# Layer-norm work of one attention layer issued twelve half-steps earlier

## The chip, the cores and the metric

The kernel runs on one core of a Trainium2 chip. Its time is the device time of one execution in microseconds (us), and the median of several executions is compared. A core has five engines that work through their own instruction queues in order and meet only at semaphores: TensorE (PE, matrix products; PEld is its weight load), VectorE (DVE), ScalarE (ACT), GpSimd (POOL) and SyncE (SP, which here only issues transfers).

## The reference

Four layers follow one another on a stream `x` of 8 batches by 512 tokens by 128 features. Each layer normalizes `x`, computes a mixing branch and a gate from the normalized rows, and adds their product:

```python
xn = _layernorm(x, axis=-1)
s = _L2_attn_ref(xn, L2_attn_Wq, L2_attn_Wk, L2_attn_Wv, L2_attn_Wo)
g = _silu(_L2_ffn_ref(xn, L2_ffn_gate_w, L2_ffn_gate_b, L2_ffn_expert_w, L2_ffn_expert_b))
x = x + s * g
```

The change concerns the third layer alone, shown above. `_L2_attn_ref` is softmax attention with 16 query heads of 8 features, 4 key and value heads and rotary embeddings. `_L2_ffn_ref` is a gate over 8 experts of which the two with the largest logits count. `_layernorm` is `(x - mean) / sqrt(var + 1e-5)` over the 128 features of a token.

## The kernel before, in words

The attention layer is laid out in half-steps. A loop variable `h` runs from `H0` to `H1`, and each engine has its own function (`attention_pe`, `attention_act`, `attention_dve`, `attention_pool`, `attention_sp`) that walks the same `h` and issues what that engine does in it. A batch `b` occupies 32 half-steps. A half-step does two tiles of scores (128 queries by 512 keys) of the batch that is being scanned for its row maxima, and two tiles of another set of scores, `LEAD` (17) half-steps behind, that go through the exponential. For the first kind PE multiplies into one of three banks and DVE takes the maximum of each row (line 1134, tile `qmax`). For the second kind PE multiplies, ACT takes the exponential (line 1080, tile `ex`), and in every second half-step PE multiplies four of these tiles by the values (`ex,VA`). PE may issue a pair of score tiles only once DVE has read the bank three tiles back.

Everything else of a batch is hung on these half-steps by an offset: `batch_at(h, off)` answers with `b` at `h = 32 b - 17 + off`. Offsets 32 apart therefore meet in the same half-step, for neighbouring batches. The order of the code within one `h`, and the order of the half-steps, is the order of each engine's queue; when an instruction really runs is set by its semaphores.

The chain that the change touches belongs to the batch that comes next. DVE takes the statistics of four 128 x 128 tiles (`bn_stats`, line 173, tile `st_l`, offset -26) and aggregates them (`bn_aggr`, line 178, tile `mv_l`, -25). POOL adds the epsilon and takes the inverse root (`variance` and `rootinv`, lines 188 and 191, tile `rstd_l`, -24). DVE writes the normalized rows (`normed`, line 95, tile `xn_l`, four instructions, -23). PE transposes these rows through the shared bank `misc` (line 195, offset -22), ACT copies them to `XNT`, and the projections to queries, keys, values and router logits follow at offsets -21 to -6.

POOL's other work in a batch is: four multiplications of the spread gate by `XNT` (line 1241, tile `ST`, offsets 8, 11, 14 and 17), three multiplications of expert weights by scales for the next layer (line 1199, tiles `wv`, `w`, `w1`, offsets 10, 13 and 19), the finishing of queries (lines 1215 to 1221, offset -17) and of keys (lines 1225 to 1234, offset -12), and the product of the attention output with the reciprocal denominators of an earlier batch (line 1248, tile `ao_l`, offset 65). That product waits for a transfer that follows DVE's reciprocal (line 1181, offset 58). SP brings in the spread gates at offsets 4 to 11. The eight-expert products on PE (`l_w,ST`) stand at offsets 21, 23, 27 and 29, and the output projection at 67.

Modulo 32, the chain of batch `b + 1` stands at half-steps 6 to 9 of batch `b`, the first gate multiplication at 8.

Of the kernel before, what the change touches and what calls it, by code (L numbers as in the profile page):

```python
# [78 lines left out]
def build(nc, a, out):  # L79
# [91 lines left out]
    def bn_stats(w, b):  # L171
        for q in range(NQ):
            last = V.bn_stats(w["st"][:, q, :], X[:, b * NQ + q, :])  # L173
        return last

    def bn_aggr(w):
        for q in range(NQ):
            last = V.bn_aggr(w["mv"][:, q, :], w["st"][:, q, :])
        return last

    def normed(w, b):
        for q in range(NQ):
            last = ts(w["xn"][:, q, :], X[:, b * NQ + q, :],
                      w["mv"][:, q, 0:1], w["rstd"][:, 1, q:q + 1], ALU.subtract, ALU.mult)
        return last

    def variance(w):
        return G.tensor_scalar(w["rstd"][:, 0, :], w["mv"][:, :, 1], LN_EPS, None, ALU.add)

    def rootinv(w):  # L190
        return G.tensor_tensor(w["rstd"][:, 1, :], w["rstd"][:, 0, :], expo[:], ALU.pow)
# [759 lines left out]
    LEAD = 17  # L951
    HALF = 32
    TILES = HALF * 2
    NH, NTILE = HALF * NB, TILES * NB
    H0, H1 = -LEAD - 26, NH + LEAD + 20
    OFF = {"xnT": -22, "q": -21, "qs": -19, "k": -17, "ks": -14, "lg": -12, "v": -6, "gT": -1, "m0": 9, "m1": 17,
           "f0": 21, "f1": 23, "m2": 25, "f2": 27, "f3": 29, "m3": 33, "wo": LEAD + 50}
    LATE = ("q", "qs", "k", "ks", "f0", "f1", "f2", "f3")
# [3 lines left out]
    def batch_at(h, off):  # L962
        b, rest = divmod(h + LEAD - off, HALF)
        return b if rest == 0 and 0 <= b < NB else None
# [157 lines left out]
    def attention_dve():  # L1122
# [7 lines left out]
        for h in range(H0, H1):  # L1130
            for j in pair_at(h + LEAD):
                b, r, q, g = j // TILES, j // 16 % 4, j // 4 % 4, j % 4
                V.wait_ge(sc_sem, j + 1)
                V.tensor_reduce(qmax[:, b % 2, r, 4 * g + q:4 * g + q + 1], sc_bank[j % 3][:], AX_X, ALU.max  # L1134
                                ).then_inc(mx_sem, 1)
            if (b := batch_at(h, -26)) is not None:
                bn_stats(wl, b).then_inc(*dve3.one("stats"))
            if (b := batch_at(h, -25)) is not None:
                V.wait_ge(*dve3.at("stats", b))
                bn_aggr(wl).then_inc(*dve3.one("aggr"))  # L1140
            if (b := batch_at(h, -23)) is not None:
                V.wait_ge(*pool3.at("rstd", b))
                normed(wl, b).then_inc(*dve3.one("xn"))
            if (b := misc_at(h, "q")) is not None:
# [48 lines left out]
    def attention_pool():  # L1193
        G.memset(QS[0][:].bitcast(F32), 0.0).then_inc(qs_zero, 1)
        for h in range(H0, H1):
            for k in scales_at(h, (10, 13, 19)):
                wt, n, e = SCALES[k]
                G.wait_ge(sc_load[k % 2], 32 * (k // 2 + 1))
                G.tensor_tensor(wt[:, e, :], wt[:, e, :], scb[:, k % 2, :], ALU.mult).then_inc(sc_done, 1)
            if (b := batch_at(h, -24)) is not None:  # L1200
                G.wait_ge(*dve3.at("aggr", b))
                variance(wl).then_inc(*pool3.one("var"))
                G.wait_ge(*pool3.at("var", b))
                rootinv(wl).then_inc(*pool3.one("rstd"))
                if b == 0:
                    for k in range(2):
                        last = G.memset(VA[k][:], 0.0)
                    last.then_inc(va_zero, 1)
                    G.wait_ge(va_zero, 1)
                    for k in range(2):  # L1210
                        last = G.memset(VA[k][:, :, :, HD:HD + 1], 1.0)
                    last.then_inc(va_ready, 1)
# [101 lines left out]
    attention_pe()  # L1314
    attention_act()
    attention_dve()
    attention_pool()
    attention_sp()
    ph2.close()
# [626 lines left out]
```

## Time and profile before

| what | value |
|---|---|
| median of 3 runs | 1677.52 us (1672.52 to 1680.57) |
| the profiled execution | 1682.32 us, its span 1681.0 us |
| mean granted TensorE clock in it | 0.796 of full speed |
| busy in the span | PE 1242.1 us, DVE 954.3 us, ACT 737.0 us, POOL 492.6 us |
| attention layer | about 476 to 1125 us of the span |
| chain that ended last, by engine | PE 60%, DVE 17%, POOL 8%, issue 7% |

The busy shares are averages over four layers that are limited by different engines. The chain that ended last is followed back from the last instruction and names what was waited for at each step. The views by time list instructions with their start, their duration, how many of a kind were merged, and in brackets how long the engine idled before them and what released it. Granted clock 1.00 stands for 2.4 GHz and 0.50 for 1.2 GHz; values between are means of a stretch.

### The profile page before, as it was taken

How to read it: one execution, taken by the hardware profiler on the slowest of the kernel's cores; microseconds unless marked ns; L12 is line 12 of the kernel's file. 1: busy time of each engine (PE TensorE's matmuls, PEld its weight loads, DVE VectorE, ACT ScalarE, POOL GpSimd, SP SyncE). 2: the span in 40 equal slices, each digit the busy share in tenths (PEclk: the TensorE clock that was granted, in tenths of full speed). 3: DMA queues.
4: the chain of work that ended last, by engine and by line, in shares of the span. 5: the costliest groups of instructions: out<-in, count | busy, mean ns of one | idle time of the engine just before them, and what ended most of it. 6: DMA issues, size and time to landing. Idle time of an engine off the chain costs nothing.

```text
span 1681.0 us, 22222 instructions
## 1 busy us (share of the span) xinstructions
PE 1242.1 (74%) x6242; PEld 669.2 (40%) x6242; DVE 954.3 (57%) x2500; ACT 737.0 (44%) x1911; POOL 492.6 (29%) x469
## 2 busy tenths in 40 slices
PE   5203999996944878779787797837668998888980
PEld 3101777673321424325242342415124554544550
DVE  5643777548356687876878876427344243534224
ACT  4443666541310556555555566614023344343343
POOL 1274444304032241423315233003761121111120
PEclk7555999956955778878787896857569999999995
DMA  9311222221013133222232322000110010000005
GB/s 343 112 53 48 59 58 58 64 78 50 1 37 96 21 99 88 54 96 35 92 68 72 104 35 90 15 17 9 53 49 24 23 29 24 26 26 26 22 22 153
DMA packets 74069, 102.07 MB, mean 61 GB/s; under 512 B 15353, under 2 KB 52770, under 8 KB 73506
## 3 DMA queue, kind: packets, MB, share of 16 engines
q1 hardware_dynamic: 63602, 80.08, 17.4%
q0 software_dynamic: 9344, 20.07, 3.6%
q8 instruction: 58, 0.95, 0.2%
q10 hardware_dynamic: 1008, 0.51, 0.1%
q14 instruction: 57, 0.47, 0.1%
HBM read 71.25 MB, written 30.29 MB: 60 GB/s over the span
## 4 chain that ended last, share of the span: by engine, by line
PE 60%; DVE 17%; POOL 8%; issue 7%; ACT 4%; DMA 3%; SPq 1%; ACTq 0%; DVEq 0%; POOLq 0%
PE bank L101 54%; DVE qmax L1134 5%; PE bank L195 5%; POOL x_scr L1760 4%; POOL x_scr L659 4%; DVE xn_l L95 3%; DMA yk<-y_scr 1%; DVE ub L98 1%; DVE X L92 1%; PE bank L1660 1%; DVE st_l L173 1%; DVE hT L634 1%; ACT ex L1080 1%; DVE XE L95 1%; ACT ST L530 1%
## 5 line engine op out<-in xcount | busy, mean ns | idle before, releaser
L1134 DVE TENSOR_REDUCE qmax<-bank 128x1 f32<-128x512 f32 x512 | 328.9, 684 | 136.8 <-PE bank L101 131.9
L1080 ACT ACTIVATE ex<-bank 128x512 f32<-128x512 f32 x512 | 277.7, 594 | 205.7 <-PE bank L101 204.3
L101 PE MATMUL bank<-QS,KS 32*128 32x512 f32 x512 | 149.8, 576 | 63.2 <-DVE qmax L1134 54.9
L101 PE MATMUL bank<-KS,QS 24*128 24x512 f32 x512 | 159.4, 589 | 15.7 <-DVE qmax L1134 10.2
L98 DVE SCALAR_TENSOR_TENSOR ub<-ST,decay,BXT 128x8 f32<-128x8 f32 x511 | 114.9, 225 | 97.9 <-ACT ST L530 79.3
L101 PE MATMUL bank<-ex,VA 128*32 128x512 f32 x1024 | 167.3, 732 | 0.0
L1765 POOL DMA_INDIRECT y_scr<-yb,di x72 | 70.2, 975 | 317.9 <-ACT yb L1722 313.2
L530 ACT ACTIVATE ST<-ub 128x8 f32<-128x8 f32 x512 | 106.0, 207 | 125.2 <-DVE ub L98 105.6
L101 PEld LDWEIGHTS bank<-QS,KS 32*128 32x128 f32 x512 | 57.5, 211 | 219.3 <-ACT ex L1080 206.8
L92 DVE TENSOR_TENSOR vy<-ge,bank 128x512 f32<-128x512 f32 x72 | 49.5, 687 | 140.4 <-PE bank L101 124.3
L664 POOL DMA_INDIRECT y_scr<-yb,di x72 | 68.7, 955 | 112.4 <-ACT yb L561 110.0
L101 PE MATMUL bank<-w,xT 128*128 x144 | 80.2, 639 | 17.2 <-ACT xT L1704 13.5
L490 PE MATMUL bank<-ident,xb 128*128 128x128 f32 x72 | 20.3, 282 | 91.7 <-DMA xb<-x_scr 91.7
L101 PE MATMUL bank<-w,vyT 128*128 x576 | 77.5, 278 | 6.8 <-ACT xT L1704 6.2
L1241 POOL TENSOR_TENSOR ST<-ST,XNT 128x1024 f32<-128x1024 f32 x32 | 75.4, 2355 | 15.0 <-DMA ST<-gate_d 15.0
L101 PE MATMUL bank<-WA,xT 128*128 x144 | 78.4, 627 | 1.3 <-ACT xT L566 0.8
L101 PE MATMUL bank<-WB,hT 128*128 x576 | 76.2, 275 | 1.2 <-DVE hT L634 1.1
L1760 POOL DMA_INDIRECT x_scr<-XE,slot x64 | 63.7, 995 | 40.5 <-issue 40.5
L101 PE MATMUL bank<-l_w,ST 128*128 128x128 f32 x512 | 75.1, 307 | 0.0
L659 POOL DMA_INDIRECT x_scr<-XE,slot x64 | 61.6, 963 | 46.0 <-DVE long_l L92 26.8
L101 PE MATMUL bank<-wv,xT 128*128 x144 | 74.3, 598 | 0.0
L101 PEld LDWEIGHTS bank<-w,vyT 128*128 128x128 f32 x576 | 70.8, 194 | 7.6 <-issue 7.6
(299 smaller groups left out, 2267.6 us busy)
## 6 DMA issues: line engine op xcount, KB each, us to landing
ST<-gate_d SPq DMA_DIRECT2D x32, 512.0 KB, 5.6
x_scr<-in_fill SPq DMA_DIRECT2D x2, 4680.0 KB, 19.1
xb<-x_scr SPq DMA_DIRECT2D x144, 65.0 KB
yk<-y_scr SPq DMA_DIRECT2D x16, 512.0 KB, 4.1
QS<-qhl SPq DMA_DIRECT2D x96, 64.0 KB
w<-in_l_w SPq DMA_DIRECT2D x16, 256.0 KB, 4.6
scb<-in_l_s SPq DMA_DIRECT2D x16, 256.0 KB, 5.8
y_scr<-yb,di POOLq DMA_INDIRECT x144
```

The costliest lines, as they stand in the source:

```text
L95: return V.tensor_scalar(o, x, s1, s2, op0, op1) if op1 is not None else V.tensor_scalar(o, x, s1, s2, op0)
L98: return V.scalar_tensor_tensor(out=o, in0=x, scalar=s, in1=y, op0=op0, op1=op1)
L101: return PE.matmul(o, l, r, start=start, stop=stop)
L195: last = PE.transpose(dst[:, q * P:(q + 1) * P], src(q), ident[:])
L530: A.activation(HT[:, t, :], ub[:], ACT.Tanh).then_inc(chain_h, 1)
L659: G.indirect_dma_start(x_scr0, bass.IndirectOffsetOnAxis(ap=slot0[:, k, i:i + 1], axis=0), XE0[:, i, :], None).then_inc(x0_sorted, 16)
L664: G.indirect_dma_start(y_scr0, bass.IndirectOffsetOnAxis(ap=di0[j % YR][:], axis=0), yb0[j % YR][:], None).then_inc(y0_out[j % YR], 16)
L1080: A.activation(ex[:, n % 8, :], se_bank[n % 3][:], ACT.Exp, scale=SM_SCALE).then_inc(ex_sem, 1)
L1134: V.tensor_reduce(qmax[:, b % 2, r, 4 * g + q:4 * g + q + 1], sc_bank[j % 3][:], AX_X, ALU.max).then_inc(mx_sem, 1)
L1241: G.tensor_tensor(own, own, XNT[:, b, q * P:(q + 1) * P].unsqueeze(1).to_broadcast([P, NE, P]), ALU.mult).then_inc(gated2, 1)
L1760: G.indirect_dma_start(x_scr, bass.IndirectOffsetOnAxis(ap=slot[:, k, i:i + 1], axis=0), XE[:, i, :], None).then_inc(x_sorted, 16)
L1765: G.indirect_dma_start(y_scr, bass.IndirectOffsetOnAxis(ap=di[j % YR][:], axis=0), yb[j % YR][:], None).then_inc(y_out[j % YR], 16)
```

## The change

Four offsets and the loop's start are changed. The statistics move from -26 to -38, the aggregation from -25 to -37, the variance and inverse root from -24 to -36 and the normalized rows from -23 to -35. `H0` is lowered by 12, so that the loop still reaches the first batch's statistics. No instruction is added, removed or reshaped, and the transposes stay at -22.

```diff
-    H0, H1 = -LEAD - 26, NH + LEAD + 20
+    H0, H1 = -LEAD - 38, NH + LEAD + 20
...
-            if (b := batch_at(h, -26)) is not None:
+            if (b := batch_at(h, -38)) is not None:
                 bn_stats(wl, b).then_inc(*dve3.one("stats"))
-            if (b := batch_at(h, -25)) is not None:
+            if (b := batch_at(h, -37)) is not None:
                 V.wait_ge(*dve3.at("stats", b))
                 bn_aggr(wl).then_inc(*dve3.one("aggr"))
-            if (b := batch_at(h, -23)) is not None:
+            if (b := batch_at(h, -35)) is not None:
                 V.wait_ge(*pool3.at("rstd", b))
                 normed(wl, b).then_inc(*dve3.one("xn"))
...
-            if (b := batch_at(h, -24)) is not None:
+            if (b := batch_at(h, -36)) is not None:
                 G.wait_ge(*dve3.at("aggr", b))
                 variance(wl).then_inc(*pool3.one("var"))
```

Modulo 32 the chain of the next batch now stands at half-steps 26 to 29. On DVE, before, in one batch from its reciprocal to the next batch's normalized rows (`x14` means fourteen maxima in a row):

```order
L1181 RECIPROCAL rc<-rc 128x64
L1134 TENSOR_REDUCE qmax<-bank 128x1 x14
L98 SCALAR_TENSOR_TENSOR th<-th,gt 128x512
L1134 TENSOR_REDUCE qmax<-bank 128x1 x4
L98 SCALAR_TENSOR_TENSOR th<-bank,th 128x512
L92 TENSOR_TENSOR X<-X,th 128x512
L1134 TENSOR_REDUCE qmax<-bank 128x1 x6
L173 BN_STATS st_l<-X 128x6 x4
L1134 TENSOR_REDUCE qmax<-bank 128x1 x2
L178 BN_AGGR mv_l<-st_l 128x2 x4
L1134 TENSOR_REDUCE qmax<-bank 128x1 x4
L95 TENSOR_SCALAR xn_l<-X,mv_l,rstd_l 128x128 x4
```

And now, on the same engine, from the statistics to the maxima ahead of the next batch's query product:

```order
L173 BN_STATS st_l<-X 128x6 x4
L1181 RECIPROCAL rc<-rc 128x64
L1134 TENSOR_REDUCE qmax<-bank 128x1 x2
L178 BN_AGGR mv_l<-st_l 128x2 x4
L1134 TENSOR_REDUCE qmax<-bank 128x1 x4
L95 TENSOR_SCALAR xn_l<-X,mv_l,rstd_l 128x128 x4
L1134 TENSOR_REDUCE qmax<-bank 128x1 x8
L98 SCALAR_TENSOR_TENSOR th<-th,gt 128x512
L1134 TENSOR_REDUCE qmax<-bank 128x1 x4
L98 SCALAR_TENSOR_TENSOR th<-bank,th 128x512
L92 TENSOR_TENSOR X<-X,th 128x512
L1134 TENSOR_REDUCE qmax<-bank 128x1 x18
```

The statistics now come ahead of the reciprocal instead of behind the update of `X`, and eighteen maxima in a row stand where the chain was.

On POOL, before, between the last key operation and the second gate multiplication:

```order
L1234 TENSOR_TENSOR KS<-k_0_l 128x512
L1248 TENSOR_TENSOR ao_l<-od_l,rb_l 128x512
L188 TENSOR_SCALAR rstd_l<-mv_l 128x4
L191 TENSOR_TENSOR rstd_l<-rstd_l,expo 128x4
L1241 TENSOR_TENSOR ST<-ST,XNT 128x1024
L1199 TENSOR_TENSOR wv<-wv,scb 128x512
L1241 TENSOR_TENSOR ST<-ST,XNT 128x1024
```

And now, on POOL at the same place:

```order
L1234 TENSOR_TENSOR KS<-k_0_l 128x512
L188 TENSOR_SCALAR rstd_l<-mv_l 128x4
L191 TENSOR_TENSOR rstd_l<-rstd_l,expo 128x4
L1248 TENSOR_TENSOR ao_l<-od_l,rb_l 128x512
L1241 TENSOR_TENSOR ST<-ST,XNT 128x1024
L1199 TENSOR_TENSOR wv<-wv,scb 128x512
L1241 TENSOR_TENSOR ST<-ST,XNT 128x1024
```

The variance and inverse root have passed the product `ao_l`, and the gate multiplications no longer stand behind them. PE, ACT and SP issue the same instructions in the same order as before.

## Rows read from the trace of the kernel before

**Rows 1.** The page, the chain that ended last, by line.

```profile
PE bank L101 54%; DVE qmax L1134 5%; PE bank L195 5%; POOL x_scr L1760 4%; POOL x_scr L659 4%; DVE xn_l L95 3%; DMA yk<-y_scr 1%; DVE ub L98 1%; DVE X L92 1%; PE bank L1660 1%; DVE st_l L173 1%; DVE hT L634 1%; ACT ex L1080 1%; DVE XE L95 1%; ACT ST L530 1%
```

**Rows 2.** That chain in order of time: start us, us, what.

```profile
528.33 5.62 DVE xn_l L95 x4
...
601.29 6.88 DVE xn_l L95 x4
...
959.15 6.87 DVE xn_l L95 x4
```

**Rows 3.** Tile `xn_l`, all its writers: duration ns min/median/max, first and last start us.

```profile
L95 DVE TENSOR_SCALAR xn_l<-X,mv_l,rstd_l x64: 314/344/2391, 384.0 to 963.6; 128x128 f32<-128x128 f32 x64
```

**Rows 4.** Instructions in order of time, half-steps 3 to 11 of one batch.

```profile
803.01 0.50 PE L101 MATMUL bank<-QS,KS 32*128 32x512 f32 x2 [0.29 <-DVE qmax L1134]
...
810.14 0.86 DVE L173 BATCH_NORM_STATS2 st_l<-X 128x6 f32<-128x128 f32 x4
...
811.73 0.79 PE L101 MATMUL bank<-QS,KS 32*128 32x512 f32 x2 [1.43 <-DVE qmax L1134]
...
812.56 0.23 POOL L188 TENSOR_SCALAR rstd_l<-mv_l 128x4 f32<-128x4 f32 x1 [17.68 <-DVE mv_l L178]
...
813.89 2.35 POOL L1241 TENSOR_TENSOR ST<-ST,XNT 128x1024 f32<-128x1024 f32 x1
...
816.43 6.94 DVE L95 TENSOR_SCALAR xn_l<-X,mv_l,rstd_l 128x128 f32<-128x128 f32 x4
...
820.96 2.34 POOL L1241 TENSOR_TENSOR ST<-ST,XNT 128x1024 f32<-128x1024 f32 x1
...
823.52 1.08 PE L195 MATMUL bank<-ident,xn_l 128*128 128x128 f32 x4 [4.79 <-DVE xn_l L95]
824.54 0.79 PE L101 MATMUL bank<-QS,KS 32*128 32x512 f32 x2
```

**Rows 5.** The same half-steps of the last batch, which has no next batch.

```profile
1013.68 0.49 PE L101 MATMUL bank<-QS,KS 32*128 32x512 f32 x2 [0.29 <-DVE qmax L1134]
...
1016.17 0.69 DVE L92 TENSOR_TENSOR X<-X,th 128x512 f32<-128x512 f32 x1
1016.58 2.49 POOL L1241 TENSOR_TENSOR ST<-ST,XNT 128x1024 f32<-128x1024 f32 x1 [10.22 <-DMA ST<-gate_d]
...
1019.02 0.78 PE L101 MATMUL bank<-QS,KS 32*128 32x512 f32 x2 [0.90 <-DVE qmax L1134]
...
1030.26 0.79 PE L101 MATMUL bank<-QS,KS 32*128 32x512 f32 x2
```

**Rows 6.** DVE and POOL in order of time, half-steps 26 to 30 of one batch.

```profile
643.11 0.54 DVE L1181 RECIPROCAL rc<-rc 128x64 f32<-128x64 f32 x1
644.28 1.29 DVE L1134 TENSOR_REDUCE qmax<-bank 128x1 f32<-128x512 f32 x2 [0.62 <-PE bank L101]
...
648.35 1.29 DVE L1134 TENSOR_REDUCE qmax<-bank 128x1 f32<-128x512 f32 x2 [0.21 <-PE bank L101]
649.82 1.27 POOL L1248 TENSOR_TENSOR ao_l<-od_l,rb_l 128x512 f32<-128x512 f32 x1 [16.01 <-DMA rb_l<-rec_d]
650.92 1.29 DVE L1134 TENSOR_REDUCE qmax<-bank 128x1 f32<-128x512 f32 x2 [1.28 <-PE bank L101]
```

**Rows 7.** Stretches: us, busy (x) PE PEld DVE ACT POOL, PEclk, DMA, GB/s.

```profile
1020.00:1048.00 28.00, 23.01 (x110) 5.34 (x102) 16.60 (x26) 14.96 (x30) 10.79 (x6) 0.50 0.21 73
741.45:816.52 75.07, 61.33 (x376) 28.34 (x372) 55.43 (x107) 40.09 (x81) 23.35 (x18) 0.77 0.27 69
890.45:959.15 68.70, 54.21 (x376) 23.60 (x372) 55.44 (x107) 40.07 (x81) 23.34 (x18) 0.86 0.30 76
601.29:959.15 357.86, 289.57 (x1864) 127.98 (x1860) 277.20 (x531) 200.42 (x405) 116.74 (x86) 0.81 0.28 73
```

**Rows 8.** DVE and POOL in order of time, ahead of the first scores.

```profile
502.06 1.36 DVE L92 TENSOR_TENSOR sel_l<-iota,ixf_l 128x32 f32<-128x32 f32 x2
502.09 1.29 POOL L1234 TENSOR_TENSOR KS<-k_l 128x512 fp32r<-128x512 f32 x1
```

## The prediction

> **What bounds the kernel now.** I read the chain that ended last first, because busy shares mix four layers. By line it is mostly PE's products, but the normalized rows of the attention layer, a small operation, hold 3% [rows 1]. In order of time they stand on the chain seven times, once for each batch but the first: 5.62 us at 528.33, then six times, between 601.29 and 959.15, 6.87 to 6.88 us [rows 2]. Over all 64 such instructions the median is 0.344 us [rows 3], so four of them are worth 1.38 us. The reader is to see that each group of four costs five times its work.
>
> The instructions in order of time say why. POOL idles 17.68 us because its queue stands at the variance, which waits for DVE's aggregates. Released at 812.56, it lets out everything queued behind: the first gate multiplication at 813.89, and two more with two scale multiplications between them without a pause, the last from 820.96 for 2.34 us [rows 4]. DVE starts its four instructions at 816.43 and needs 6.94 us, to 823.37, within a tenth of the end of that last multiplication (823.30). The group got through only as POOL's operations ended. Behind it in DVE's queue stand the maxima, and PE has three banks for them: it idled 4.79 us until the rows came, and issued the score pair of half-step 11 at 824.54. ACT, fed by PE, stood too. So in this place the wait of DVE for POOL ends last, for everybody.
>
> **The change part by part.** All removed waiting is in batches 1 to 7 (the first batch's rows run ahead of any gate).
>
> Batches 2 to 7, the place that is left. Nothing is saved in work; what goes is the wait and, from a stretch where DVE is behind, the work itself. The last batch is a control that the trace holds: no batch follows it, so the chain is absent there. Its score pairs of half-steps 3 and 11 start at 1013.68 and 1030.26, 16.58 us apart [rows 5]; in the batch shown with the chain they start at 803.01 and 824.54, 21.53 us apart [rows 4]. The control lacks the transposes, 1.08 us on PE [rows 4]. Lower bound of the saving: 21.53 - 16.58 - 1.08 = 3.87 us. The control is slow for another reason: its pairs go from 0.49 to 0.78 us at 1019.02, the granted clock having fallen to its lower level, while in the other batch the first slow pair is at 811.73, two half-steps later. The clock falls before the stall, so removing the stall need not keep it up. With that batch's own fall: 8.72 us from 803.01 to 811.73, then three half-steps at the control's low-clock rate, (1030.26 - 1019.02) / 5 = 2.25 us each, then the transposes: 8.72 + 6.74 + 1.08 = 16.54, and the saving is 5.0 us. Upper bound: all that DVE drops there was in the way, 6.94 + 0.86 = 7.8 us [rows 4]. I take 5.0, the batch's own clock, which also lies nearer to the control than to the upper end.
>
> Batches 2 to 7, the place that is new. DVE now takes the statistics (0.86 us) behind the maxima of half-step 26, where it idled 0.62 us after the reciprocal: 0.24 us late, with PE busy on an expert product and not waiting. The normalized rows come behind the maxima of half-step 29, which end at 649.64, into an idle time of 1.28 us [rows 6]: 1.38 us of work, 0.1 us late. But the product `ao_l` on POOL starts there too. It starts 6.71 us after the reciprocal does (643.11 to 649.82), so with the reciprocal 0.86 us later it would come at about 650.7, inside the rows' 649.64 to 651.02, and could hold one of the four for its 1.27 us. Lower end 0 (the gap takes it all), or even a little below if the later reciprocal smooths PE's stretch, which no row suggests; upper end 0.24 + 0.1 + 1.27 = 1.6 us. That product belongs to a batch three back, so batch 2 is free of it. I take 0.6: the late part is partly covered by the third bank.
>
> The wait that moved: POOL now stands at the variance before `ao_l`, waiting for aggregates of half-step 27. Behind it are only `ao_l`, whose transfer arrives later anyway, and gates not yet loaded. DVE's wait for the inverse root is unchanged, two half-steps behind the aggregates. SP's queue is the same; its scale loads wait for POOL's multiplications, which come earlier.
>
> Batch 1. It runs ahead of the first scores now, behind the keys of batch 0, where DVE is idle; its 5.62 us wait becomes 0 on the chain, of which 1.38 us was work. I count 5.62 - 1.38 = 4.2 us (up to 5.6).
>
> The gate multiplications start as their transfers land, about 5 us earlier. Under maxima, which read the banks, I cost that at nothing: in the stretch before, maxima ran beside them undelayed.
>
> Here a rule speaks against the change. A row shows a DVE operation with two inputs in SBUF held: two selections of 128 x 32 took 1.36 us while a 1.29 us POOL product ran [rows 8]. The Trainium skill, SBUF — State Buffer, section "SBUF: two separate sides", says that a DVE operation with two SBUF inputs also locks against a POOL operation that reads SBUF, for the whole instruction. The trace agrees with it. The freed gate multiplications come near such an operation, the update of `X`: in the control the update starts at 1016.17 and the first gate multiplication, released by its transfer, at 1016.58 [rows 5]. There DVE came 0.41 us first and lost nothing; it is a rival below.
>
> Sum: 6 x 5.0 + 4.2 - 6 x 0.6 = 30.6 us. The profiled execution took 1682.32 us (span 1681.0), which gives 1651.7. It lies 4.8 us above the median of the runs, 1677.52, inside their spread; from the median the forecast is 1646.9, say **1647 us**.
>
> **The rivals.**
> - The clock stays up through half-steps 6 to 10, now that DVE drops its work there: the upper saving, 6 x 7.8 + 4.2 - 3.6 = 47 us, 1630 us. For it: the fall comes where DVE held PE back. Against it: the control's clock fell without the chain, and earlier.
> - The update of `X` loses the race for the port in every batch: 6 x 2.35 us (one gate multiplication, rows 4) = 14 us back, 1661 us. Against it: the 0.41 us above, and both hang on the same half-step.
> - The change moves the collision rather than removing it: the rows meet `ao_l`, saving at its lower and cost at its upper bound: 6 x (3.87 - 1.6) + 4.2 = 18 us, 1660 us.
> - Slower: the low clock spreads. The stall had no part in lowering the clock, and without it low-clock stretches may last longer: the control kept 0.50 for 28 us with PE busy 23.01 of them, until denser products came [rows 7]. Two batches with the same instructions (376 on PE in each) show the price: 75.07 us at a mean clock of 0.77, 68.70 us at 0.86, so 6.4 us for 0.09. Each batch gains 5.0 - 0.6 = 4.4 us; with batch 1 the gain is gone when the mean falls from 0.81 to about 0.74. At 0.68 a batch pays 9.2 us: 6 x 4.8 - 4.2 = 25 us slower, 1702 us. Against it: in every middle batch the dense query and key products of half-steps 11 to 18 follow, and these stay.
>
> **How the numbers follow.** Forecast 71%, clock stays up 12%, race for the port 6%, moved collision 7%, slower 4%. The forecast's own range is 1635 to 1658: the chance of one or two batches more or fewer with the low clock in their expert products, 6.4 us each. The range goes from 1624 (all of the upper bounds, batch 1 at 5.6 and no cost at the new place: 1677.5 - 46.8 - 5.6 = 1625) to 1662, which takes in the two weaker gains. A change under 0.5%, 8.4 us, is about what a measurement of this kernel can't tell from none. Faster than that: 92%; within it 5% (the weaker gains with the clock against them); slower 3%.
>
> **What would show it.** In the changed profile the four instructions of `xn_l` should take 1.4 us, or up to 2.7 where `ao_l` runs beside them, and no longer stand on the chain; POOL's long idle time should end with a transfer and not with the aggregates; the pairs of half-steps 3 and 11 should lie 16 to 17.7 us apart; the granted clock should still fall near half-step 6 to 8 and return with the query products. The step is wrong if the rows still take over 4 us, if DVE's update of `X` takes over 2 us, or if the time between the maxima at half-steps 26 to 30 grows by over 2 us.

## The result

The changed kernel took 1621.62 us (median of 4 runs, 1614.95 to 1633.08) against 1679.05 us for the kernel before, measured beside it: 0.966 of the time, 95% interval 0.963 to 0.969. That is 57 us less, where 31 were forecast, and 2.4 us below the low end of the range. The profiled execution took 1617.6 us, its span is 1616.3. Executions of one kernel differ with the granted clock (the kernel before, over all its runs here: 1660 us at a mean of 0.81 to 1708 us at 0.78); the ratios leave out those more than 1.5% above the kernel's fastest, the medians and ranges do not.

The chain of the changed kernel by line no longer has the normalized rows, nor the statistics; in [rows 1] the rows held 3%:

```profile
PE bank L101 55%; DVE qmax L1134 5%; PE bank L195 5%; POOL x_scr L1760 4%; POOL x_scr L659 4%; DVE ub L98 1%; DMA yk<-y_scr 1%; DVE X L92 1%; ACT ex L1080 1%; PE bank L1660 1%; DVE q_l L92 1%; DVE hT L634 1%; ACT xT L1704 1%; DVE XE L95 1%; ACT ST L530 1%
```

Its `xn_l` tile in the attention layer (number of instructions, then shortest, median and longest in ns). The longest was 2391 ns in [rows 3]; the 998 ns here are an instruction of the first batch, ahead of any score:

```profile
L95 DVE TENSOR_SCALAR xn_l<-X,mv_l,rstd_l x32: 330/340/998, 486.6 to 888.3; 128x128 f32<-128x128 f32 x32
```

The instructions around the new place in one batch (the half-steps of [rows 6]). POOL now spends its wait for the aggregates in a stretch where nothing is queued that could run; the rows take 1.11 us for four; `ao_l` comes 0.24 us after their end:

```profile
758.67 0.86 DVE L173 BATCH_NORM_STATS2 st_l<-X 128x6 f32<-128x128 f32 x4
759.45 0.53 DVE L1181 RECIPROCAL rc<-rc 128x64 f32<-128x64 f32 x1
...
761.50 0.23 POOL L188 TENSOR_SCALAR rstd_l<-mv_l 128x4 f32<-128x4 f32 x1 [10.61 <-DVE mv_l L178]
...
765.10 1.11 DVE L95 TENSOR_SCALAR xn_l<-X,mv_l,rstd_l 128x128 f32<-128x128 f32 x4
766.45 1.28 POOL L1248 TENSOR_TENSOR ao_l<-od_l,rb_l 128x512 f32<-128x512 f32 x1 [3.59 <-DMA rb_l<-rec_d]
```

And the place that was left, half-steps 3 to 11 (those of [rows 4]), from the score pair at 773.85 to the one at 789.29:

```profile
773.85 0.50 PE L101 MATMUL bank<-QS,KS 32*128 32x512 f32 x2 [0.29 <-DVE qmax L1134]
...
776.33 0.69 DVE L92 TENSOR_TENSOR X<-X,th 128x512 f32<-128x512 f32 x1
...
777.29 2.36 POOL L1241 TENSOR_TENSOR ST<-ST,XNT 128x1024 f32<-128x1024 f32 x1 [9.56 <-DMA ST<-gate_d]
...
781.22 0.79 PE L101 MATMUL bank<-QS,KS 32*128 32x512 f32 x2
...
787.28 0.50 PE L101 MATMUL bank<-QS,KS 32*128 32x512 f32 x2 [0.62 <-DVE qmax L1134]
...
788.71 0.66 PE L195 MATMUL bank<-ident,xn_l 128*128 128x128 f32 x4
789.29 0.50 PE L101 MATMUL bank<-QS,KS 32*128 32x512 f32 x2
...
790.05 1.13 PE L101 MATMUL bank<-XNT,l_q 128*128 128x512 f32 x2 [0.25 <-ACT XNT L1090]
```

The two pairs lie 15.44 us apart; they were 21.53 apart in [rows 4]. The first slow pair (0.79 us) still comes at half-step 7 to 8, but the pairs are fast again at 787.28, before the transposes and 2.8 us before the first query product. The forecast had them slow until that product.

To follow this over all batches I cut each batch in two: from the start of the update of `X` to the start of the last key operation `KS` on POOL (half-steps 4 to 20, the place left lies in it), and from there to the next update of `X` (the expert products and the new place). The kernel before was profiled a second time, and the changed one too. The kernel before, second profile, `X` update to keys in batches 2 to 6 (stretch, length, busy time of PE, PEld, DVE, ACT and POOL with the number of instructions, granted clock, DMA share, GB/s):

```profile
657.40:696.46 39.06, 28.68 (x178) 10.22 (x170) 33.43 (x61) 21.13 (x41) 20.80 (x15) 0.83 0.35 97
723.17:764.78 41.61, 30.85 (x178) 10.56 (x170) 34.48 (x61) 21.12 (x41) 20.78 (x15) 0.75 0.34 91
791.50:833.15 41.65, 30.90 (x178) 10.55 (x170) 34.49 (x62) 21.13 (x41) 20.77 (x15) 0.75 0.33 91
859.87:901.62 41.75, 29.74 (x178) 10.40 (x170) 34.47 (x61) 21.13 (x41) 20.79 (x15) 0.80 0.34 89
928.35:970.29 41.94, 30.89 (x178) 10.57 (x170) 34.39 (x61) 21.11 (x41) 20.79 (x15) 0.76 0.32 91
```

The changed kernel, second profile, the same stretches:

```profile
643.09:674.74 31.65, 24.76 (x179) 9.34 (x171) 26.55 (x49) 20.94 (x41) 19.75 (x14) 1.00 0.44 119
701.47:736.60 35.13, 28.44 (x178) 10.22 (x170) 26.55 (x50) 21.10 (x41) 19.57 (x14) 0.85 0.39 108
763.32:801.80 38.48, 32.95 (x178) 11.01 (x170) 26.70 (x49) 21.12 (x41) 19.70 (x13) 0.73 0.36 98
828.52:865.94 37.42, 31.45 (x178) 10.68 (x170) 26.63 (x49) 21.13 (x41) 19.70 (x13) 0.77 0.37 99
892.67:927.84 35.17, 28.43 (x178) 10.19 (x170) 26.56 (x50) 21.06 (x41) 19.67 (x14) 0.85 0.41 108
```

The means are 41.20 and 35.57 us, 5.6 less (in the first profiles 42.19 and 35.38, 6.8 less). The rows also split the gain. At nearly the same clock (0.75 to 0.76 before, 0.73 to 0.77 after) the kernel before needs 41.6 to 41.9 us and the changed one 37.4 to 38.5: about 4 us are the stall itself. What is left, 1.6 to 2.8 us, goes with the clock, whose mean over these stretches rose from 0.78 (0.75 in the first profile) to 0.84.

### The profile page after: what moved, and what is told of

Its sections match the earlier page's. It is cut to its first block, busy times and chain, and to the rows that moved or that the text cites. A ratio compares the mean times of both kernels' runs of the same rounds, so it can differ in the third digit from the quotient of the medians.

```text
span 1616.3 us, 22222 instructions
## 1 busy us (share of the span) xinstructions
PE 1207.5 (75%) x6242; PEld 658.0 (41%) x6242; DVE 915.1 (57%) x2500; ACT 736.2 (46%) x1911; POOL 494.7 (31%) x469
## 4 chain that ended last, share of the span: by engine, by line
PE 61%; DVE 14%; POOL 9%; issue 7%; ACT 5%; DMA 3%; SPq 1%; ACTq 0%; DVEq 0%; POOLq 0%
PE bank L101 55%; DVE qmax L1134 5%; PE bank L195 5%; POOL x_scr L1760 4%; POOL x_scr L659 4%; DVE ub L98 1%; DMA yk<-y_scr 1%; DVE X L92 1%; ACT ex L1080 1%; PE bank L1660 1%; DVE q_l L92 1%; DVE hT L634 1%; ACT xT L1704 1%; DVE XE L95 1%; ACT ST L530 1%
## 5 line engine op out<-in xcount | busy, mean ns | idle before, releaser
L101 PE MATMUL bank<-QS,KS 32*128 32x512 f32 x512 | 140.1, 538 | 62.3 <-DVE qmax L1134 52.1
L101 PE MATMUL bank<-KS,QS 24*128 24x512 f32 x512 | 149.3, 551 | 15.3 <-DVE qmax L1134 9.8
L101 PE MATMUL bank<-ex,VA 128*32 128x512 f32 x1024 | 154.9, 681 | 0.0
L664 POOL DMA_INDIRECT y_scr<-yb,di x72 | 68.8, 956 | 112.3 <-ACT yb L561 110.0
L101 PE MATMUL bank<-w,vyT 128*128 x576 | 77.3, 278 | 6.8 <-ACT xT L1704 6.3
L659 POOL DMA_INDIRECT x_scr<-XE,slot x64 | 61.7, 964 | 46.0 <-DVE long_l L92 26.8
L101 PEld LDWEIGHTS bank<-WB,hT 128*128 128x128 f32 x576 | 70.0, 192 | 1.6 <-issue 1.6
```

The lines of the kernel that those rows point to most:

```text
L101: return PE.matmul(o, l, r, start=start, stop=stop)
L659: G.indirect_dma_start(x_scr0, bass.IndirectOffsetOnAxis(ap=slot0[:, k, i:i + 1], axis=0), XE0[:, i, :], None).then_inc(x0_sorted, 16)
L664: G.indirect_dma_start(y_scr0, bass.IndirectOffsetOnAxis(ap=di0[j % YR][:], axis=0), yb0[j % YR][:], None).then_inc(y0_out[j % YR], 16)
```

## The experiments

Twelve runs; each was timed beside the kernel before, whose medians in the three sets were 1685.4, 1680.0 and 1682.3 us. "X to KS" is the mean over batches 2 to 6 of the stretch above; it starts at the update of `X` also where POOL does it.

| kernel | median us (range) | ratio to before, 95% | longest `xn_l`, batches 2 to 7, us | X to KS, us |
|---|---|---|---|---|
| before, again | 1685.0 (1663.9-1696.6) | 0.999 (0.992-1.007) | 2.39 | 41.2 |
| changed, again | 1616.7 (1614.2-1624.0) | 0.966 (0.960-0.973) | 0.34 | 35.6 |
| rows back | 1635.3 (1629.3-1637.8) | 0.971 (0.964-0.978) | 2.38 | 37.5 |
| gates wait | 1628.4 (1626.1-1630.3) | 0.968 (0.961-0.974) | 0.34 | 35.9 |
| POOL beside rows | 1634.9 (1632.5-1640.1) | 0.971 (0.965-0.978) | 1.30 | 34.3 |
| DVE held 6.9 us | 1654.5 (1653.2-1664.4) | 0.985 (0.978-0.993) | 0.34 | 41.1 |
| early place | 1651.1 (1645.7-1655.2) | 0.986 (0.978-0.995) | 0.34 | 37.3 |
| PE kept busy | 1625.6 (1623.3-1626.8) | 0.971 (0.963-0.979) | 0.34 | 35.3 |
| X on POOL | 1597.8 (1594.7-1604.1) | 0.955 (0.949-0.961) | 0.34 | 32.7 |
| before, X on POOL | 1655.5 (1640.6-1657.3) | 0.987 (0.973-1.001) | 2.39 | 39.2 |
| X and gate on POOL | 1606.3 (1602.3-1608.0) | 0.960 (0.949-0.971) | 0.34 | 33.6 |
| DVE held 0.86 us | 1630.9 (1626.2-1636.0) | 0.976 (0.964-0.987) | 0.34 | 36.9 |

**Rows back.** The changed kernel with only the normalized rows returned to the old half-step; statistics and inverse root stay early.

```
-            if (b := batch_at(h, -35)) is not None:
+            if (b := batch_at(h, -23)) is not None:
                 V.wait_ge(*pool3.at("rstd", b))
```

> The changed kernel with the normalized rows alone put back to -23 (half-step 9); statistics, aggregates and inverse root stay early, so POOL no longer stands at the variance and its gates run as their transfers land. Lock theory (rows wait for POOL's multiplications as they end): the rows meet what is left of the gates, one or two of them, 2.4 to 4 us per batch instead of 6.9, and the time lies between the two kernels, 1632 to 1648 us. Rival, POOL's standing in its queue was the loss and the rows only a symptom: rows at 1.4 us wherever they stand, 1620 to 1630 us. Rival, the lead of twelve half-steps itself is what helps: near the kernel before, 1670 to 1680 us.

The groups took 4.12, 1.10, 1.11, 2.79, 1.54 and 1.30 us, less than the lock theory said in four of six; the time lies in its range. With POOL's wait gone, its multiplications follow their transfers and meet the rows only sometimes; no group came near 6.9 us without the wait that lets out several multiplications in a row.

**Gates wait.** The kernel before, its place unchanged, but POOL's first gate multiplication of a batch waits until the next batch's rows are done.

```
                 if (b := batch_at(h, (8, 11, 14, 17)[q])) is not None:
+                    if q == 0 and b + 1 < NB:
+                        G.wait_ge(*dve3.at("xn", b + 1))
                     G.wait_ge(gx_load[q], 16 * (b + 1))
```

> The kernel before, with one wait added: the first gate multiplication of a batch waits until the next batch's normalized rows are written, so no multiplication runs beside them; the chain stays at half-steps 6 to 9. Lock theory: the rows take 1.4 us, the low-clock stretch around them shrinks from 20 to about 10 us, and what is left against the changed kernel is the DVE work in that place, 0.86 + 0.37 + 1.38 = 2.6 us a batch: 1632 to 1645 us. Rival, the place itself (DVE work in a stretch where DVE is behind) is the main loss: 1655 us or more. Rival, later gates hold up the expert products: 1675 us or more.

In one batch of this kernel, in order of time, the rows stand in the old place with nothing beside them, 1.10 us instead of [rows 4]'s 6.94, and the multiplication behind them:

```profile
726.22 0.23 POOL L188 TENSOR_SCALAR rstd_l<-mv_l 128x4 f32<-128x4 f32 x1 [17.75 <-DVE mv_l L178]
...
730.09 1.10 DVE L95 TENSOR_SCALAR xn_l<-X,mv_l,rstd_l 128x128 f32<-128x128 f32 x4
731.28 2.35 POOL L1243 TENSOR_TENSOR ST<-ST,XNT 128x1024 f32<-128x1024 f32 x1 [3.70 <-DVE xn_l L95]
```

This is the cleanest test of the mechanism. POOL's 17.75-us wait is still there and so is all of DVE's work; only the overlap is gone, and that alone gave 57.0 us by the medians, of the 57 to 63 that the change gave in its two sets; the time is 3.6 us under the lock theory's range. The place in itself is worth what is left between the medians (1628.4 against 1621.6 and 1616.7), 7 to 12 us over the whole kernel. Two of its five stretches from the update of `X` to the keys, the shortest and the longest (columns as above):

```profile
656.67:691.00 34.33, 27.43 (x178) 9.68 (x170) 28.55 (x62) 21.05 (x41) 20.87 (x15) 0.90 0.38 108
718.44:755.85 37.41, 31.44 (x178) 10.60 (x171) 28.64 (x62) 21.14 (x41) 20.85 (x16) 0.77 0.35 101
```

DVE is busy 2.0 us longer in them than in the changed kernel (28.6 against 26.6 us), with the chain's work that stays here, and yet their mean is 35.9 against 35.6 us, at a clock of 0.83 against 0.84. So in these batches nearly all of the gain goes with the stall and not with the chain's own work.

**POOL beside rows.** The changed kernel with seven added POOL products of 128 x 448 (8.47 us, results unused) behind the inverse root in batches 2 to 7, so that the rows collide in the new place.

```
                 rootinv(wl).then_inc(*pool3.one("rstd"))
+                if b >= 2:
+                    for i in range(7):
+                        G.wait_ge(dm_sem, 7 * (b - 2) + i + 1)
+                        G.tensor_tensor(dm[:], cosq[:, 0, 0:448], cosq[:, 1, 0:448], ALU.mult).then_inc(dm_sem, 1)
```
(left out: the new tile and its semaphore, and at the start of POOL's function the zeroing of the tile and one wait)

> The changed kernel with seven POOL products of 128 x 448 on constants (about 1.1 us each, results unused) queued behind the inverse root of batches 2 to 7, so that they run while the rows are written at half-step 29. Lock theory: rows of these batches take 4 to 5 us again, and each batch loses 2.5 to 4 us (the gap of 1.3 us hides a part), 1640 to 1650 us, more if the clock falls too. Rival, what helped was taking the work out of the DVE-bound stretch: rows unchanged near 1.1 to 1.4 us or their stretching hidden, 1618 to 1628 us.

The two in order of time, in one batch of this kernel:

```profile
642.51 8.47 POOL L1212 TENSOR_TENSOR dm<-cosq 128x448 f32<-128x448 f32 x7
...
644.80 3.84 DVE L95 TENSOR_SCALAR xn_l<-X,mv_l,rstd_l 128x128 f32<-128x128 f32 x4
```

The group took 3.84 us, 2.73 more than in the changed kernel, and the stretch from the keys to the next update of `X` went from 26.7 to 29.7 us in five of six batches. So the new place is free for 1.1 us of rows because of its gap, and not for more. The time, 1634.9 us, lies between the two theories' ranges. The later stretch, from the update of `X` to the keys, was shorter than in the changed kernel (34.3 against 35.6 us), which takes part of the price back. In batch 2 the price was higher: keys to keys took 71.8 us, as in the kernel before and 10.6 more than in the changed kernel, although nothing stood in the old place. There the clock fell behind the held rows (the rows' own time, and what followed):

```profile
576.70:580.54 3.84, 2.32 (x21) 1.05 (x19) 3.84 (x6) 1.25 (x3) 3.53 (x5) 1.00 0.00 0
580.54:608.00 27.46, 22.66 (x106) 6.14 (x106) 17.16 (x28) 15.35 (x30) 11.69 (x7) 0.51 0.34 111
```

**DVE held 6.9 us.** The changed kernel with 32 statistics instructions (results unused) on DVE at half-step 9 of batches 1 to 6, where the rows used to be; no POOL involved.

```
+            if (b := batch_at(h, -23)) is not None and b >= 2:
...
+                for i in range(32):
+                    last = V.bn_stats(dm[:, i, :], ident[:])
```

> The changed kernel with 32 extra statistics instructions on a constant tile (about 0.215 us each, 6.9 us, results unused) on DVE at half-step 9 of batches 2 to 7: the old stall's length at the old place, without POOL. Clock theory (the stall itself lengthens the stretch at the lower clock, from about 10 to about 20 us, and so costs more than its length): 8 to 10 us a batch, 1670 to 1682 us, low stretches near 20 us again. Rival, the clock's gain was chance between two profiles: low stretches stay near 10 us plus the stall, the loss is 6 x 6.4 = 38 us or less, 1655 to 1662 us.

Two of its stretches from the update of `X` to the keys (columns as above):

```profile
648.17:688.05 39.88, 29.73 (x178) 10.47 (x171) 32.64 (x82) 21.13 (x41) 19.65 (x13) 0.83 0.34 96
714.77:755.93 41.16, 31.20 (x179) 10.72 (x171) 32.64 (x82) 21.14 (x41) 19.63 (x14) 0.75 0.31 92
```

The stretches look like those of the kernel before: 41 us at a clock of 0.75 in most. A hold of DVE without POOL brings back both the time of the stretch and the low clock, as the clock theory said of the clock. On the time that theory was wrong: each 6.9 us cost 5.5 us, not 8 to 10, and the kernel took 1654.5 us, half a us under the rival's range. So part of the hold lies in time in which DVE waits anyway.

**Changed, again.** No edit.

> The changed kernel once more, not altered. The first profile had a low-clock stretch of only 6.5 us in the last batch, where the kernel before, with the same instructions there, had 34 us. Theory (the gain of the place left is real, the last batch's clock is chance): the stretches near half-steps 6 to 10 of batches 1 to 6 are again 7 to 17 us long and never 20, X update to keys again 34 to 37.5 us per batch; the last batch may have either length, which moves the time by some 9 us; the time lies in 1612 to 1635. Rival (the whole clock pattern is chance, so the first profile was a lucky one): stretches of 20 us in some of the middle batches, 40 us or more from the X update to the keys there, and a median of 1640 or more.

The stretches are shown above: one batch ran at full clock, one at 0.73. Single stretches ran wider than the theory's 34 to 37.5 us (31.7 to 38.5), none reached the rival's 40, and the median agrees with the first (1616.7). From the last batch's keys to the second update of `X` behind them it took 89.2 us, as long as the kernel before (89.9 us in both its profiles); the 80.5 us of the changed kernel's first profile are therefore not owed to the change. Whether the kernel before can end as early is not shown.

**Before, again.** No edit.

> The kernel before once more, not altered, for a second profile. If the stall fixes what follows it, every middle batch again has rows of 6.9 us, about 20 us of low clock behind half-step 6, and 41.8 to 43.1 us from the X update to the keys. The low clock in the expert products (12.4 us above 26.7 per batch in the first profile, summed over six batches) and the last batch's 34 us of it are then chance, and may come out anywhere from 0 to 13 us and from 7 to 34 us. Rival: they too follow from the stall and come out as in the first profile, 12 us and 34 us. Time 1660 to 1693 in any case.

The rows stalled again (6.9 us in five batches, 6.1 in one), and the stretches took 39.1 to 41.9 us, a little under the 41.8 to 43.1 expected. The low clock in the expert products, which had cost the first profile 12.4 us, was absent (26.71 to 26.73 us from the keys to the update of `X` in all six batches), and the profiled execution took 1666.3 us instead of 1682.3; all runs of this kernel spread from 1660 to 1708. The last batch was slow again.

**Early place.** The changed kernel with the whole chain at half-steps 0 to 3, before the gate multiplications, but under maxima that leave DVE little time.

```
-            if (b := batch_at(h, -35)) is not None:
+            if (b := batch_at(h, -29)) is not None:
                 V.wait_ge(*pool3.at("rstd", b))
```
(statistics, aggregates and root likewise, from -38, -37, -36 to -32, -31, -30; `H0` follows)

> The chain stands at -32 to -29, half-steps 0 to 3 of a batch: POOL has no multiplication in its queue there, but DVE has maxima in every half-step and little idle time. Lock theory (only POOL beside the rows made the group slow): the four take 1.1 to 1.4 us, and the cost of the place is at most the chain's own work on DVE, 0.86 + 1.1 us in 6 batches, 12 us: 1620 to 1634. Rival (it is the place where DVE is short of time that costs, POOL or not): DVE's 2 us push the maxima back, PE stands and the low clock comes earlier and stays over 17 us: 40 us or more from the X update to the keys, 1640 to 1655.

One batch in order of time:

```profile
788.65 1.11 DVE L95 TENSOR_SCALAR xn_l<-X,mv_l,rstd_l 128x128 f32<-128x128 f32 x4
789.67 0.68 DVE L98 SCALAR_TENSOR_TENSOR th<-bank,th 128x512 f32<-128x512 f32 x1
790.06 2.34 POOL L1241 TENSOR_TENSOR ST<-ST,XNT 128x1024 f32<-128x1024 f32 x1 [2.72 <-DMA ST<-gate_d]
790.39 2.55 DVE L92 TENSOR_TENSOR X<-X,th 128x512 f32<-128x512 f32 x1
...
792.87 1.27 DVE L1134 TENSOR_REDUCE qmax<-bank 128x1 f32<-128x512 f32 x2
...
793.69 0.79 PE L101 MATMUL bank<-QS,KS 32*128 32x512 f32 x2 [3.79 <-DVE qmax L1134]
```

The rows of batches 2 to 7 were fast, and the kernel still lost 34 us to the changed one (5.5 of them in batch 1, whose chain stands beside the first scores again). The time lies in the rival's range, though the stretches are 37.3 us where it had 40 or more. Neither theory named one of the reasons: the chain made DVE late for the update of `X`, the gate multiplication came 0.33 us before it, and the update took 2.55 us instead of 0.69 while PE stood for 3.79 us; 2.35 to 2.71 us in each of the five batches in which it came second. It is the race for the port that the prediction had as a rival, in another place. In the changed kernel the update is 0.96 us ahead. The race is only part of the loss: from the update to the keys a batch loses 1.7 us to the changed kernel, and ahead of the update, from the keys on, 1.4 to 3.0 us (28.1 to 29.7 against 26.7). Batch 2, which has no update of `X`, lost 7.6 us (68.8 against 61.2, keys to keys); what that is owed to is not shown. The Trainium skill, SBUF — State Buffer, section "SBUF: two separate sides", says that whichever of two such operations starts first holds the shared ports for its whole length; these rows agree, since the update ends only 0.54 us after the multiplication.

**PE kept busy.** The changed kernel with every score product of half-steps 4 to 9 issued twice.

```
+                if 4 <= (h + LEAD) % HALF <= 9:
+                    mm(se_bank[n % 3][:], KS[b % 2][rows, kt * P:(kt + 1) * P], QS[b % 2][rows, r, :])
                 mm(se_bank[n % 3][:], KS[b % 2][rows, kt * P:(kt + 1) * P], QS[b % 2][rows, r, :]).then_inc(se_sem, 1)
```
(and the same for the other product)

> In half-steps 4 to 9 of every batch each score product is issued twice (the first result is overwritten by the same one), which fills part of PE's 0.9 us waits for the maxima there. Theory that the low clock follows PE's idle time, of which the removed stall of 4.8 us was the largest piece: the stretches near half-steps 6 to 10 shrink from about 10 us to under 4 in most batches, X update to keys falls from 35.4 to about 32 us, 7 x 3 us: about 1600. Rival (the low clock there comes from what PE did earlier, and idle time in these half-steps has no part in it): the stretches stay 7 to 17 us, and each of about four half-steps in them pays the 0.4 to 0.8 us of the added products: 1625 to 1645.

One of its three fast stretches and the slowest of the five:

```profile
645.57:680.03 34.46, 27.75 (x198) 10.17 (x190) 26.55 (x49) 21.18 (x41) 19.69 (x14) 0.95 0.40 110
706.76:744.47 37.71, 31.36 (x198) 11.16 (x190) 26.54 (x49) 21.37 (x41) 19.69 (x13) 0.82 0.34 100
```

The first theory held on the clock: 0.82 to 0.95 in the five stretches, mean 0.91, against 0.84. It failed on the time: the added products took back what the clock gave (35.3 against 35.5 us), and the whole is 9 us slower, at the low end of the rival's range. A higher granted clock is no gain by itself.

**X on POOL.** The changed kernel with the update of `X` taken from DVE and given to POOL.

```
-                V.wait_ge(*misc_taken("wo", b))
-                tt(x_tiles(b), x_tiles(b), th[b % 2][:], ALU.add).then_inc(x2_done, 1)
...
+            if (b := batch_at(h, LEAD + 51)) is not None:
+                G.wait_ge(*misc_taken("wo", b))
+                G.tensor_tensor(x_tiles(b), x_tiles(b), th[b % 2][:], ALU.add).then_inc(x2_done, 1)
```

> The update of X (0.69 us on DVE, in half-step 4 to 5, where every half-step waits for DVE's maxima) is done by POOL, ahead of the gate multiplications in its queue. Theory (after the change DVE bounds these half-steps and POOL there is free): 0.69 us less per batch, 8 x 0.69 = 5.5 us, 1612 to 1622. Rival (POOL's operation, over 2 us, holds back the gates and scales behind it, and its time beside DVE's statistics or the last batch's end is paid): no change or up to 10 us slower, 1622 to 1632.

The update takes 1.27 us on POOL, in idle time, ahead of the gate multiplication (this kernel's instructions in order of time, and below them its stretches from the update of `X` to the keys):

```profile
762.87 1.27 POOL L1249 TENSOR_TENSOR X<-X,th 128x512 f32<-128x512 f32 x1 [8.52 <-DVE th L98]
764.10 2.36 POOL L1239 TENSOR_TENSOR ST<-ST,XNT 128x1024 f32<-128x1024 f32 x1
```

```profile
643.01:678.42 35.41, 30.18 (x178) 10.45 (x170) 25.87 (x48) 21.09 (x41) 20.88 (x14) 0.81 0.38 106
705.19:736.09 30.90, 24.72 (x178) 9.32 (x170) 25.77 (x48) 20.90 (x41) 20.90 (x15) 1.00 0.45 122
762.87:793.76 30.89, 24.70 (x179) 9.31 (x171) 25.78 (x49) 20.89 (x41) 21.00 (x15) 1.00 0.46 122
```

The fastest version: 1597.8 us, 19 us under the changed kernel where the theory had 5.5. At full clock the stretch is 0.75 us shorter (30.90 against 31.65), which is the update's own time; but three of five stretches now run at full clock, where one of ten did in the changed kernel's two profiles, and the mean falls by 2.8 us. That gives 14 of the 19.8 us between this profile and the changed kernel's second. The last batch, at full clock here, gives 11.9 more (77.3 against 89.2 us, but only 3.2 against the changed kernel's first profile), and what follows takes some 6 back. The Trainium skill, Perfetto Trace Analysis, section "Optimizing Scalar/DVE Operations", warns that moving work between DVE and POOL might not help, since they share a read port. Here it helped: POOL has 8.52 us of idle time at that place, and DVE's work beside it, maxima from PE's banks, kept its rate (six in 4.10 us in both kernels).

**Before, X on POOL.** The same edit in the kernel before.

> The kernel before, with the update of X given to POOL, as in the version that took 1598 us. Theory (in the kernel before DVE stands for POOL there, so 0.69 us less on DVE only lets the chain begin sooner; the rows still meet the multiplications): rows of 6.9 us again, low stretches of about 20 us, X update to keys some 0.7 us less than 42: 5 to 8 us faster than the kernel before. Rival (the two edits are independent and both keep the clock up): 2.7 us per batch and more, 16 to 20 us faster.

Two of its stretches, update of `X` to keys:

```profile
664.48:705.00 40.52, 29.66 (x178) 10.43 (x170) 33.51 (x60) 21.09 (x41) 22.05 (x16) 0.79 0.33 94
731.78:770.00 38.22, 26.90 (x178) 10.06 (x170) 32.55 (x60) 21.08 (x41) 22.08 (x16) 0.91 0.34 100
```

The theory was right on the rows (a group of 6.09 us stood in the batch looked at, the longest row 2.39 us) and too low by the stretches: 2.0 us less in each than in the second profile of before, 3.0 less than in the first. On the whole time it is open: 27 us by the medians, 9.0 by the two profiled executions (1666.3 and 1657.3), and an interval that just touches no change. The five stretches with the stall ran at a clock of 0.79 to 0.91, and the changed kernel had one at 0.73 without it. So the stall alone does not fix the clock; that DVE's work ahead of it weighs too is my reading, from these stretches alone.

**X and gate on POOL.** The fastest version with one more DVE product (0.68 us, half-step 1 to 2) given to POOL, as a multiplication and an addition.

> The 1598-us version, with DVE's product of the gate's tanh part (0.68 us in half-step 1 to 2) also done by POOL, as a multiplication and an addition. Theory (DVE's maxima set the pace from half-step 1 to 10, and every piece taken from DVE there is gained, more so where it keeps the clock up): 0.68 us in each batch, and fewer of the 10-us to 14-us low stretches that were left in two of six batches: 1580 to 1593. Rival (with the clock up already, what is left there hides under the third bank, or POOL's 2.5 us before the output product make that product late): 1595 to 1605.

The rival came in, 1.3 us above its range. DVE's time was saved where PE did not wait for it (26.4 instead of 26.8 us from the keys to the update of `X`), and X to KS was 30.9 us at full clock as before, but three of five stretches ran at 0.81 and took 35.3 to 35.5 us. How often the clock stays up differs between these two kernels by one stretch in five, too few to rank them by it.

**DVE held 0.86 us.** The changed kernel with four statistics instructions on DVE in half-step 5 of batches 1 to 6.

> The changed kernel, with four more statistics instructions (0.86 us in all, results unused) on DVE in half-step 5 of batches 1 to 6. Amplification theory (a piece of DVE time in these half-steps makes PE wait and brings a longer low clock, so it costs two to three times itself): low stretches of 10 us become 17 to 20, X update to keys 37.4 to 39.4 instead of 35.5: 12 to 22 us slower than the changed kernel, 1629 to 1640. Rival (it costs what it takes, 6 x 0.86 = 5 us): 1620 to 1626, with stretches of 7 to 10 us as before.

Two of its stretches, the slower ones:

```profile
707.52:744.93 37.41, 31.45 (x178) 10.61 (x170) 27.34 (x54) 21.13 (x41) 19.70 (x14) 0.77 0.36 100
771.66:810.17 38.51, 33.01 (x178) 11.03 (x170) 27.42 (x54) 21.12 (x41) 19.69 (x13) 0.73 0.36 99
```

14 us slower than the changed kernel in the set before, 9 slower than in its first (1630.9 against 1616.7 and 1621.6), for 5.2 us of work; by the stretches of the profiles 1.4 us for each 0.86, with a mean clock of 0.80. The time is in the amplification theory's range. The stretch, 36.9 us, is under its 37.4 to 39.4, and 1.4 us is less than the two to three times that it said, though more than the rival's 0.86.

## Why the prediction was right and where it failed

The mechanism was right in what it said of the rows. They take 1.1 us, are off the chain, and POOL's wait for the aggregates ends without anything behind it that could run; [rows 4]'s group was slow because POOL's multiplications ran beside it, as "gates wait" shows with the place left unchanged. Not all of the signs that it named came in: POOL's long idle time became two, of which the one ahead of the first gate (9.56 us) ends with a transfer, as forecast, and the one in the new place (10.61 us) still with the aggregates; the pairs of half-steps 3 and 11 lie 15.44 us apart and not 16 to 17.7; and the clock returned before the query products. The size was wrong. The two profiles that compare best are the second ones (1666.3 and 1617.7 us, 48.6 apart), since neither has a low clock in the expert products and both have the slow last batch:

| term | forecast, us | measured, us |
|---|---|---|
| batch 1 | 4.2 | 5.8 (58.14 to 52.34, keys to keys) |
| batch 2, place left | 5.0 | 10.7 (71.84 to 61.16, keys to keys) |
| batches 3 to 7, place left | 5 x 5.0 | 5 x 5.6 |
| batches 2 to 7, place new | -6 x 0.6 | 0 |
| last batch, ahead of and behind the scores | 0 | 4.1 (what is left) |
| sum | 30.6 | 48.6 |

Of the 18 us between the sums, the place left has 8.7 (5.7 of them in batch 2), the new place 3.6, batch 1 1.6 and the rest 4.1.

*The step that failed* is the saving at the place left, 5.0 us a batch, and in it the sentence that the clock falls before the stall, so that removing it "need not keep it up". It took three half-steps at the control's low rate and let the clock return only with the query products. In the trace it returned before them (2.8 us before in the batch shown), or did not fall. The direct part was right: at equal clock the two kernels differ by about 4 us, and the lower bound was 3.87. What was missing is that the stall lengthens the time that PE runs at the lower level. Counted in slices of 0.5 us, the lower level lasts 14 to 26 us (mean 20) in the stretches from the update of `X` to the keys of the kernel before, and 0 to 21 (mean 11) in the changed one, over both profiles of each. "Gates wait", which takes away the stall and leaves the chain, has 7 to 17 (mean 12); "DVE held 6.9 us", which puts a hold back without POOL, has 14 to 21 (mean 19).

Batch 2 has the largest piece, keys of batch 1 to keys of batch 2, the kernel before and then the changed one (second profiles):

```profile
558.85:630.69 71.84, 58.06 (x384) 26.47 (x381) 55.52 (x113) 41.14 (x83) 22.07 (x17) 0.83 0.23 62
```

```profile
555.19:616.35 61.16, 51.75 (x384) 24.89 (x380) 49.73 (x112) 40.95 (x83) 22.24 (x16) 0.97 0.28 73
```

The same 384 products; the clock goes from 0.83 to 0.97. What of this is the stall stays open: "gates wait", without it, took 71.3 us here at 0.79, and "DVE held 6.9 us", with a hold, 68.2 at 0.92. No update of `X` falls into this batch, so DVE has 0.69 us less to do there, as in "X on POOL"; that this keeps the changed kernel's clock up is not shown. The rival "the clock stays up" was given 12% and decided for all batches at once; what happens is in between, batch by batch, so its 7.8 us a batch should have been one end of a mean, not another world.

The control in the last batch misled: it ran at the lower level for 34 us in both profiles of before, and in one of the changed kernel's two for 6.5. One batch of one execution was taken as the rate of the others.

*Smaller terms.* Batch 1 gave its upper end and a little more. The new place costs nothing: 26.7 us from the keys to the update of `X` at full clock in both kernels. `ao_l` starts 7.0 us behind the reciprocal, not 6.7, and the rows are done 0.24 us before. That rival (moved collision) has its price from "POOL beside rows", 3.0 us a batch. The race for the port did not happen (all updates took 0.69 us), by a lead of 0.96 us; "early place" shows what it costs. The slower rival fell: the clock went up.

*The base.* The low end of the range, 1624, is one less than the sum behind it, 1625. The forecast was subtracted from the median of three runs of before. This kernel's runs spread over 48 us, and its first profile holds 12.4 us of low clock in expert products that its second has not. The medians lie 57 to 63 us apart, the first two profiles 64.7 and the two second profiles 48.6. So some 9 of the 57 us are in no row of the table. Whether the change also makes those falls rarer stays open: the first two profiles of before and changed had 12.4 and 4.6 us of them, the second two none.

## What to carry to other kernels

When an engine sits ahead of PE in a stretch where PE waits, a microsecond of it has two prices: the wait, and the clock at which PE then runs. No fixed factor came out of these runs. From the update of `X` to the keys, 0.86 us added cost 1.4 us and 0.69 us taken away gave 2.8, but 6.9 us added cost 5.5, and the 2.0 us of chain work that "gates wait" leaves in the old place cost 0.4. Give such a term a range, and measure it at its place. Where two engines exclude each other, look at what is released by the same event, and measure the lead of the next pair too: a move that makes one group fast can let another lose its race by a third of a microsecond. And take the base and the control from more than one execution when the granted clock of equal stretches differs in the profile.

## What the runs showed of the hardware

- The same PE work (178 or 179 recorded instructions) took 31.65 to 38.48 us in one execution, at granted clocks of 1.00 to 0.73, with DVE's work the same to 0.15 us.
- Four DVE operations of 0.34 us each, one SBUF tile in and one out, took 6.94 us beside a row of POOL operations of 1.3 to 2.3 us, 3.84 us beside POOL products of 1.2 us, and 1.10 us in the same place without POOL beside them. Maxima read from PE's banks were not held: six took 4.10 us beside a POOL multiplication.
- A two-input DVE operation of 0.69 us started 0.33 us behind a POOL multiplication of 2.34 us took 2.55 us; 0.96 us ahead of it, it took 0.69 us.
- More PE work raised the mean clock of the stretches (0.84 to 0.91) without shortening them (35.3 us against 35.5).
